# Layer 0's feed-forward: the steps that end a tile queued one to three slots later, and the first tiles of two stages prepared in the stage before

### Which function is being tuned?

```python
# x: (16, 2048, 1024); _layernorm over the last axis
x = x + _layernorm(_L0_attn_ref(_layernorm(x), ...))   # scan over tokens, three projections
x = x + _layernorm(_L0_ffn_ref(_layernorm(x), ...))    # the stage that the change acts on most
x = x + _layernorm(_L1_attn_ref(_layernorm(x), ...))   # ternary weights, attention over 16 heads per token
x = x + _layernorm(_L1_ffn_ref(_layernorm(x), ...))    # low rank, gelu

def bit_linear(x, w):     # act_quant: rounded to 127 steps by the token's largest magnitude
    return einsum('bsd,hd->bsh', act_quant(x), weight_quant(w))   # weight_quant: -1, 0, 1 by the mean magnitude

def _L0_ffn_ref(x, w1, conv_w, conv_b, w2):            # 1024 -> 4096 -> 1024
    h = bit_linear(x, w1)
    h = silu(depthwise_conv1d(h, conv_w, conv_b))      # three taps along the tokens, for each channel
    return bit_linear(h, w2)
```

### What was edited?

The steps of a finished tile stand apart: with the tile's last eighth multiplied down in one slot, its statistics and its scale are queued one slot later, its scaled copy two and its residual sum and store three slots later (`tile_stats`, `tile_scale`, `tile_norm`, `tile_out`). In `normalise` GpSimd's centring comes one slot later than VectorE's statistics, and the small steps at slot 11 and not 10. The turn and the replication of a window's maxima move from slots 1 and 2 to 2 and 3, and the pieces of `scale_up` by one slot. Outside the windows, the first four tiles of the feed-forward are loaded, measured and centred in the last rounds of layer 0's attention, which for it has 8 buffers of its own and shares these four; the mean of the second weight is formed there as well. The first eight tiles of the attention's result are loaded in the last window of layer 1's attention and the first four measured there, and the tail multiplies the second and fourth tile into another PSUM buffer.

```diff
+        if n == 28:
+            for i in range(4):
+                lead.fetch(i, [store[i], store[20 + i]])
+        if n == NT + 1:
+            fw.mean(1, psU[0], ufree[(7, 0)])
...
+        if n >= 30:
+            for i in range(2 * n - 60, 2 * n - 58):
+                lead.normalise(i)
...
+class FfnFront:
+
+    def __init__(self, p, stk, com, dram, x_in):
+        nc = p.nc
+        self.p, self.com, self.dram = p, com, dram
+        self.x_t = x_in.rearrange("(n p) d -> n p d", p=128)
+        self.xs = [sb(stk, nc, "c_xs%d" % i, [128, 1024], F32) for i in range(4)]
...
+    def constants(self):
+        self.p.copy("sync", "c_const", self.cw[:], self.dram["conv_w"][:])
+        self.t_const = self.p.copy("sync", "c_const", self.cb[:], self.dram["conv_b"][:])
+
+    def fetch(self, n, need):
+        self.x_ld[n] = self.p.copy("sync", "c_x%d" % (n % 4), self.xs[n % 4][:], self.x_t[n],
+                                   after=need)
+
+    def normalise(self, i, k=0):
...
+        if i in (0, 2, 4, 6):
+            s = i // 2
+            n = 4 * k + s
+            x = xs[n % 4]
+            bs = bst[n % 2]
+            p.op("vector", lambda E, bs=bs, x=x: E.bn_stats(bs[:, 0, :], x[:, 0:512]),
+                 after=[x_ld[n], aggr_t.get(n - 2)], sig=False)
+            t = p.op("vector", lambda E, bs=bs, x=x: E.bn_stats(bs[:, 1, :], x[:, 512:1024]))
+            t = p.op("vector", lambda E, s=s, bs=bs: E.bn_aggr(m[:, s, :], bs[:]),
+                     after=[t, small_t.get(k - 2)])
+            aggr_t[n] = t
+        if i in (1, 3, 5, 7):
+            s = i // 2
+            n = 4 * k + s
+            x = xs[n % 4]
+            cen_t[n] = p.op("gpsimd", lambda E, s=s, x=x: E.tensor_scalar(
+                x[:], x[:], m[:, s, 0:1], None, ALU.subtract), after=[aggr_t[n]])
+        if i in (3, 5, 7, 9):
+            s = (i - 3) // 2
+            n = 4 * k + s
+            x = xs[n % 4]
+            am_t[n] = p.op("vector", lambda E, s=s, x=x: E.reduce_max(
+                s_[:, 0, s:s + 1], x[:], axis=AX.X, apply_absolute_value=True),
+                after=[cen_t[n], small_t.get(k - 2)])
+        if i == 11:
...
+            small_t[k] = p.op(g, lambda E: E.tensor_tensor(iv, rc, rs, ALU.mult), after=[t])
+
+
...
     def normalise(k, i):
         b = k % 2
...
+        s_ = sm[b]
+        if i <= 11 and k:
+            lead.normalise(i, k)
...
         if g == 7:
-            finish(k, s, t)
-
-    def finish(k, s, t):
+            ended[4 * k + s] = t
+
+    def tile_stats(k, s, t):
         n = 4 * k + s
-        o, v, q = psO[s % 2], pv[n % 2], qs[k % 3]
-        bs = bst[2 + n % 2]
+        o, v, bs = psO[s % 2], pv[n % 2], bst[2 + n % 2]
         p.op("vector", lambda E: E.bn_stats(bs[:, 0, :], o[:, 0:512]),
              after=[t, tl_t.get(n - 2)], sig=False)
         t = p.op("vector", lambda E: E.bn_stats(bs[:, 1, :], o[:, 512:1024]))
-        t = p.op("vector", lambda E: E.bn_aggr(v[:, 0:2], bs[:]), after=[t, tl_t.get(n - 2)])
-        g = "gpsimd"
+        pv_t[n] = p.op("vector", lambda E: E.bn_aggr(v[:, 0:2], bs[:]),
+                       after=[t, tl_t.get(n - 2)])
+
+    def tile_scale(k, s):
+        n = 4 * k + s
+        v, q, g = pv[n % 2], qs[k % 3], "gpsimd"
         t = p.op(g, lambda E: E.tensor_scalar(
             v[:, 2:3], v[:, 1:2], q[:, 4, s:s + 1], 1e-5, ALU.mult, ALU.add),
-            after=[t, qs_t[k], tl_t.get(n - 2)])
+            after=[pv_t[n], qs_t[k], tl_t.get(n - 2)])
         t = p.op(g, lambda E: E.tensor_tensor(
             v[:, 5:6], v[:, 2:3], com.expo[:, 0, 0:1], ALU.pow), after=[t])
         t = p.op(g, lambda E: E.tensor_tensor(
             v[:, 3:4], v[:, 5:6], q[:, 3, s:s + 1], ALU.mult), after=[t])
-        t = p.op(g, lambda E: E.tensor_scalar(
+        pv_t[n] = p.op(g, lambda E: E.tensor_scalar(
             v[:, 4:5], v[:, 0:1], -1.0, v[:, 3:4], ALU.mult, ALU.mult), after=[t])
-        tl_t[n] = p.op("scalar", lambda E: E.activation(
+
+    def tile_norm(k, s):
+        n = 4 * k + s
+        o, v = psO[s % 2], pv[n % 2]
+        tl_t[n] = ps_free["O"][s % 2] = p.op("scalar", lambda E: E.activation(
             tl[:], o[:], AF.Identity, bias=v[:, 4:5], scale=v[:, 3:4]),
-            after=[t, res_t.get(n - 1)])
-        ps_free["O"][s % 2] = tl_t[n]
+            after=[pv_t[n], res_t.get(n - 1)])
+
+    def tile_out(k, s):
+        n = 4 * k + s
         res_t[n] = p.op("gpsimd", lambda E: E.tensor_tensor(
             xr[n % 2][:], tl[:], xr[n % 2][:], ALU.add), after=[tl_t[n], resid[n]])
         store[n] = p.copy("sync", "c_y%d" % (n % 2), y_t[n], xr[n % 2][:], after=[res_t[n]])
         if n + 2 < NT:
             fetch_residual(n + 2)
 
+    ended = {}
     pieces = {}
     for n in range(8):
-        pieces.setdefault(3 + n // 2, []).append(n)
+        pieces.setdefault(4 + n // 2, []).append(n)
     for n in range(8, 32):
-        pieces.setdefault(n - 1, []).append(n)
-
-    for n in range(4):
-        fetch(n)
+        pieces.setdefault(n, []).append(n)
+
     edge_load()
     fw.dst[1] = [w2[:, n, :] for n in range(32)]
-    fw.mean(1, psR, None)
     ring = [spare.bitcast(F32)[:, 1024 * i:1024 * (i + 1)] for i in range(6)]
     rt = [spare[:, 2 * 1024 * 6 + 1024 * i:2 * 1024 * 6 + 1024 * (i + 1)] for i in range(2)]
     stream = fw.run([("round", 1, n) for n in range(32)], ring, [None] * 6, rt, None, [], 1)
     fetch_residual(0)
-    for i in range(32):
+    for i in range(12, 32):
         normalise(0, i)
     edge_k = {}
     for i in range(0, 32, 4):
@@ -960,6 +1008,15 @@
         slot = max(i for i in edge_k if 4 * (g // 2) in edge_k[i])
         first.setdefault(max(2 * g + 3, slot + 1, 12 + 2 * (g // 2) if g < 4 else 0), []).append(g)
     rounding = []
+
+    def number(k, i, d):
+        g = 32 * k + i - d - 47
+        return g // 8 if g >= 0 and g % 8 == 0 and g // 8 < NT else None
+
+    def at_end(k, i, d):
+        n = number(k, i, d)
+        return None if n is None else (n // 4, n % 4)
...
             if k < NWIN:
                 taps(k, i)
+            if at_end(k, i, 1):
+                tile_stats(*at_end(k, i, 1), ended[number(k, i, 1)])
+            if at_end(k, i, 2):
+                tile_norm(*at_end(k, i, 2))
             for n in rounding:
                 settle(*n)
             rounding = [(k - 1, n) for n in pieces.get(i, ()) if 0 <= k - 1 < NWIN]
             for n in rounding:
                 scale_up(*n)
+            if at_end(k, i, 1):
+                tile_scale(*at_end(k, i, 1))
+            if at_end(k, i, 3):
+                tile_out(*at_end(k, i, 3))
             if i >= 8 and 0 <= k - 1 < NWIN:
                 down(k - 1, i - 8)
             if i < 8 and 0 <= k - 2 < NWIN:
@@ -1036,9 +1101,9 @@
             if k == 0 and i == 24:
                 fetch_residual(1)
             if 0 <= k - 1 < NWIN:
-                if i == 1:
+                if i == 2:
                     token_max(k - 1)
-                if i == 2:
+                if i == 3:
                     replicate(k - 1)
...
+    def fetch(self, n, need):
+        self.c_ld[n] = self.p.copy("sync", "o_c%d" % (n % 8), self.cs[n % 8], self.c_t[n], after=need)
+
+    def sums_of(self, n, dump, need=()):
...
+        c, m = cs[n % NCS], sm[k % 3]
+        t1 = p.op("vector", lambda E: E.reduce_max(
+            m[:, 0, s:s + 1], c, axis=AX.X, apply_absolute_value=True),
+            after=[c_ld[n]] + list(need))
+        t2 = p.op("scalar", lambda E: E.activation(
+            dump, c, AF.Square, accum_out=m[:, 1, s:s + 1]),
+            after=[c_ld[n]] + list(need) +
+            ([meas[n - 1][1]] if n else []))
+        meas[n] = [t1, t2]
...
+        if k == NWIN - 1:
+            if i == 0:
+                for n in range(8):
+                    tail.fetch(n, [z_t[4 * k + 3], ctx_t[14], ctx_t[15]])
+            if i in (8, 10, 12, 14):
+                tail.sums_of((i - 8) // 2, zt[0][:].bitcast(BF16), [free["zt"][0]])
...
+    def target(n):
+        return psQ[:].rearrange("p c t -> p (c t)") if n in (1, 3) else psO[:]
+
     def multiply(n, half):
-        t = None
+        t, o = None, target(n)
         for c in range(8):
             t = p.op("tensor", lambda E, c=c: E.matmul(
-                psO[:, 512 * half:512 * (half + 1)], cqT[n % 2][:, c, :],
+                o[:, 512 * half:512 * (half + 1)], cqT[n % 2][:, c, :],
                 wo[:, c, 512 * half:512 * (half + 1)], start=(c == 0), stop=(c == 7)),
-                after=[cqT_t[n], free["O"]], sig=(c == 7))
+                after=[cqT_t[n]] + (free["Q"] if n in (1, 3) else [free["O"]]), sig=(c == 7))
...
-        free["O"] = tl_t[n] = p.op("scalar", lambda E: E.activation(
-            tl[:], psO[:], AF.Identity, bias=v[:, 4:5], scale=v[:, 3:4]),
+        tl_t[n] = p.op("scalar", lambda E: E.activation(
+            tl[:], target(n), AF.Identity, bias=v[:, 4:5], scale=v[:, 3:4]),
             after=[t, x3_t[n - 1] if n else None])
+
+        if n in (1, 3):
```

(147 more changed lines are left out.)

2 lines of the change are left out of this document (removed).

### What did one profiled run look like?

How to read it: one execution, slowest core, us unless ns; L and a number is a source line. 1 busy time by engine, 2 the same in 40 slices (tenths; PEclk the granted TensorE clock), 3 DMA queues, 4 the chain that set the end, 5 groups by cost and what they waited for, 6 DMA issues and landing times.

```text
span 2769.7 us, 34388 instructions; the slowest of 8 cores (2749.7 to 2769.7 us)
## 1 busy us (share of the span) xinstructions
PE 2140.3 (77%) x11460; PEld 1009.6 (36%) x11460; DVE 1907.6 (69%) x3275; ACT 1616.8 (58%) x2462; POOL 1208.9 (44%) x1431
## 2 busy tenths in 40 slices
PE   1776744669898989889887747888889469888885
PEld 0332312324343434344333313444445224333332
DVE  2557656998888887888766753787877554666553
ACT  1565544656464655455476533777778547666654
POOL 4444544135546464646343662222220144555544
PEclk9888876889999999999999968999999589999997
DMA  6576654411010111110143723544444672222111
GB/s 218 183 254 241 236 177 160 152 38 61 31 62 31 61 39 54 38 67 25 51 162 137 265 92 62 106 113 96 103 73 81 155 168 69 100 99 91 69 39 76
DMA packets 155705, 300.30 MB, mean 108 GB/s; under 512 B 77534, under 2 KB 83678, under 8 KB 155532
## 3 DMA queue, kind: packets, MB, share of 16 engines
q1 hardware_dynamic: 142136, 269.78, 31.7%
q10 hardware_dynamic: 7412, 23.09, 2.2%
q0 software_dynamic: 5984, 5.24, 1.3%
HBM read 227.29 MB, written 75.50 MB: 109 GB/s over the span
## 4 chain that ended last, share of the span: by engine, by line
PE 36%; DVE 32%; POOL 12%; ACT 10%; issue 6%; DMA 4%; ACTq 1%; SPq 0%; POOLq 0%; DVEq 0%
PE c_psH L790 8%; PE c_psO L902 5%; PE b_psP L1251 5%; DVE c_cv L805 3%; DVE c_cv L802 3%; POOL c_h2a L1083 3%; PE f_psO L1507 2%; PE a_psY L356 2%; DVE c_w L552 2%; PE b_psP L1272 2%; PE f_psH L1595 2%; ACT c_cv L796 1%; PE f_psQ L1608 1%; DVE c_mxb L834 1%; DVE c_mnb L834 1%
## 5 line engine op out<-in xcount | busy, mean ns | idle before, releaser
L790 PE MATMUL c_psH<-c_xqT,c_w 128*128 128x512 bf16 x2048 | 524.4, 403 | 108.7 <-DVE c_cv L805 107.7
L790 PEld LDWEIGHTS c_psH<-c_xqT,c_w 128*128 128x128 fp8e4 x2048 | 202.5, 102 | 378.1 <-issue 181.7
L802 DVE SCALAR_TENSOR_TENSOR c_cv<-c_psH,c_cw,c_cv 128x510 f32<-128x510 f32 x256 | 189.3, 740 | 162.8 <-ACT c_cv L796 161.7
L796 ACT ACTIVATE c_cv<-c_psH,c_cw 128x512 f32<-128x512 f32 x256 | 174.6, 682 | 211.3 <-PE c_psH L790 210.6
L902 PE MATMUL c_psO<-c_w,c_h2b 128*128 128x512 fp8e4 x1024 | 255.2, 398 | 33.7 <-DVE c_h2b L892 33.7
L902 PE MATMUL c_psO<-c_w,c_h2a 128*128 128x512 fp8e4 x1024 | 248.9, 388 | 0.0
L1312 ACT ACTIVATE b_pr<-b_psS,b_nb,b_scl 128x128 bf16<-128x128 f32 x512 | 192.1, 464 | 92.9 <-DVE b_nb L1308 92.3
L1251 PE MATMUL b_psP<-b_xqT,c_w 128*128 128x512 bf16 x1024 | 236.0, 384 | 4.7 <-DVE b_qg L1262 3.1
L1600 ACT ACTIVATE f_hs<-f_psH,f_b 128x512 bf16<-128x512 f32 x256 | 168.1, 684 | 116.7 <-PE f_psH L1595 116.6
L1083 POOL TENSOR_SCALAR c_h2a<-c_h2a,b_mv 128x1024 f32<-128x1024 f32 x32 | 92.3, 2884 | 313.5 <-DVE b_mv L1081 313.5
L885 ACT ACTIVATE c_ur<-c_uf,cmagic 128x512 f16<-128x512 f32 x256 | 179.8, 711 | 43.2 <-POOL c_uf L877 34.4
(11 more groups left out here) (287 smaller groups left out, 4566.4 us busy)
## 6 DMA issues: line engine op xcount, KB each, us to landing
a_xs<-x SPq DMA_DIRECT2D x32, 512.0 KB, 5.4
x<-a_xs ACTq DMA_DIRECT2D x32, 512.0 KB, 4.6
c_xs<-x SPq DMA_DIRECT2D x32, 512.0 KB, 3.6
c_xr<-x SPq DMA_DIRECT2D x32, 512.0 KB, 3.3
c_h2b<-c_w2t SPq DMA_DIRECT2D x32, 512.0 KB, 3.7
x<-c_xr SPq DMA_DIRECT2D x32, 512.0 KB, 2.6
c_h2a<-x SPq DMA_DIRECT2D x8, 2048.0 KB, 10.2
b_ctx<-b_cx SPq DMA_DIRECT2D x32, 512.0 KB, 4.0
```

What stands on the lines that cost most here:

```text
L790: t = p.op("tensor", lambda E, c=c: E.matmul(h[:], w1[:, c, 128 * i:128 * (i + 1)], xqT[b][:, c, :], start=(c == 0), stop=(c == 7)), after ...
L796: conv_t[(k, i)] = p.op("scalar", lambda E: E.activation(a[:], h[:], AF.Identity, scale=cw[:, 1, i:i + 1]), after=[t, t_const, silu_t.get( ...
L802: t = p.op("vector", lambda E: E.scalar_tensor_tensor(a[:, 1:511], h[:, 0:510], cw[:, 0, i:i + 1], a[:, 1:511], ALU.mult, ALU.add), after= ...
```

### What were the times without the change?

| | before |
|---|---|
| time, median of 3 | 2773.49 us (2771.88 to 2775.11) |
| profiled execution: its own time | 2771.26 us |
| its span in the trace, slowest core | 2769.7 us (cores 2749.7 to 2769.7) |
| busy over the span | TensorE 77%, VectorE 69%, ScalarE 58%, GpSimd 44% |
| feed-forward, 600 to 1430 us: busy | TensorE 738.83 us, VectorE 674.57 us, ScalarE 470.81 us, GpSimd 455.23 us |
| granted TensorE clock there | 0.95 |
| matmuls that replicate a window's scales (line 866, eight times) | first at 593.7 us, last at 1529.3 us |

### What was expected?

TensorE sets the windows' pace, with VectorE remaining as the bound near 120 us. Seven windows give 66 us, stage starts about 18, 12 and perhaps 5; about 100, less 15, gives 2688 us, range 2642 to 2735.

### Faster or slower?

The kernel now needs 5.2% less time.

The changed kernel is faster: the ratio of its time to the time before is 0.9484 (95% interval 0.9468 to 0.9501), medians 2632.68 us against 2774.3 us. In the profiled executions the same core (core 5) went from 2769.7 to 2625.6 us, 144.1 us less.

The account below looks back on a forecast made before the run.

Parts of the forecast that it names:

- this wait: At a tile's end ScalarE waits 5 us for GpSimd's small steps, 21 times, 106.6 us; TensorE then waits for late taps.
- The floor from TensorE's pace: Feed-forward windows: 32 slots of 3.45 us take about 110 us, with turns of tiles and maxima about 114 us.
- The bound from VectorE: Feed-forward windows: VectorE, busy about 110 us of 133.6, lets none get much below 120; a window put at 124 us.
- the stalls that the prediction put on top: In a window's first ten slots, with tokens measured and maxima folded together, VectorE still stalls TensorE; no separate size given.
- The second wait: Where a feed-forward window closes, TensorE waits 4 us for the folded maxima; the change takes this wait out.
- the 20 us that were missing: A window takes 133.6 us against about 114 needed; the difference is stalls, after which the clock falls, mean 0.95.
- The forecast of 18 us at the feed-forward's start: Prepared tiles save about 18 of TensorE's 23.8 us idle there; the barrier comes a few us later behind GpSimd's centring.
- The start of the tail: Second stage start, where TensorE idled 25.4 us: prepared tiles save some 12 us.
- the second PSUM buffer: At the second stage start, the tail: perhaps another 5 us saved.
- 15 us for lengthened stages: Taken off the sum of about 100 us, for work that lengthens the stages before.
- the feed-forward's last window: Bound by its weight stream, it gains nothing.
- a forecast of 86 us: Whole-kernel gain: seven windows 66, stage starts about 18, some 12 and perhaps 5, sum about 100, less 15.

### Why the prediction went the right way and not far enough

**The main cause.** The kernel is 5.2% faster mainly because ScalarE no longer waits, at the end of each token tile, for GpSimd's scale. ScalarE executes in order. Before, the scaled copy of a finished tile stood in its queue in front of the conv step of the next slot, and the copy needs four small steps of GpSimd. ScalarE's timeline of the kernel before shows it: idle for 4.43 us, then the copy, and then at 911.84 the conv step. The matmuls that this step works on, in the first row, began at 906.28 and were done 1.89 us later, so the step came 3.7 us late. At a window's first tile end the wait was longer still, 7.16 us in the last row, and TensorE then stood 4.94 us (below, at 1015.25).

```profile
906.28 1.89 PE L790 MATMUL c_psH<-c_xqT,c_w 128*128 128x512 bf16 x8
...
910.74 1.20 ACT L928 ACTIVATE c_tl<-c_psO,c_pv 128x1024 f32<-128x1024 f32 x1 [4.43 <-POOL c_pv L926]
911.84 0.68 ACT L796 ACTIVATE c_cv<-c_psH,c_cw 128x512 f32<-128x512 f32 x1
...
1011.76 1.20 ACT L928 ACTIVATE c_tl<-c_psO,c_pv 128x1024 f32<-128x1024 f32 x1 [7.16 <-POOL c_pv L926]
```

After, the copy comes two slots behind the last matmul and finds its scale nearly ready:

```profile
873.96 1.21 ACT L976 ACTIVATE c_tl<-c_psO,c_pv 128x1024 f32<-128x1024 f32 x1 [0.63 <-POOL c_pv L970]
875.07 0.68 ACT L836 ACTIVATE c_cv<-c_psH,c_cw 128x512 f32<-128x512 f32 x1
```

The prediction had named this wait. From 700 to 1400 us it came to 106.6 us before and to 18.4 after, and TensorE's wait for the taps to 45.0 and 13.6. A late conv step makes late taps, late taps leave the PSUM bank occupied, and TensorE stands. With all steps of the tile's end put back in the changed kernel, a window of the feed-forward took 132.5 us, against 117.1 changed and 133.7 before; with the copy and the residual sum alone put back it took 129.7 (and the kernel 2731.2 us against 2632.7), with the statistics and the scale alone 120.7. So 12.6 of a window's 16.5 us hang on the place of the copy and of the sum behind it. No run parted these two; with both put back, ScalarE waited 93.5 us in front of the copy and 10.7 us for what stands behind the sum on GpSimd, so the copy is the larger part by the trace, not by a run. The Trainium skill, "PSUM — Partial Sum Buffer", section "Engine vs sequencer instructions", says that the queues of ScalarE, VectorE and GpSimd are strict first in, first out. The timelines above agree: no conv step overtook a waiting copy.

**The floor from TensorE's pace was right.** The prediction worked out 114 us of work for TensorE in a window, from eight matmuls each 1.72 us. After the change TensorE was busy 114.3 us of a window of 117.2, at a clock of 1.00.

**The bound from VectorE was the step that failed.** The prediction said that no window gets much below 120 us and put it at 124, since VectorE is busy about 110 us in a window and would still stall TensorE in its first ten slots. It took 117.1: seven windows gained 115.7 us and not 66. VectorE's 110 us stayed as they were and fitted into 117, at 94% busy. The busy time alone bounds a window at 110 us; the stalls that the prediction put on top rested on no row. The trace of the kernel before spoke against them. In those slots the chain of waits ran through VectorE, but TensorE's timeline has no gap between the gap before the maxima's turn at 978.15 us and one of half a microsecond at 1006.70; the long one, 4.94 us, stood at the tile's end.

```profile
978.15 0.58 PE L848 MATMUL c_psX<-ident,c_mxb 128*128 128x128 bf16 x4 [4.16 <-DVE c_mxb L842]
978.53 3.62 PE L790 MATMUL c_psH<-c_xqT,c_w 128*128 128x512 bf16 x8
...
1006.70 1.89 PE L790 MATMUL c_psH<-c_xqT,c_w 128*128 128x512 bf16 x8 [0.51 <-DVE c_cv L805]
...
1015.25 3.57 PE L790 MATMUL c_psH<-c_xqT,c_w 128*128 128x512 bf16 x8 [4.94 <-DVE c_cv L805]
```

That VectorE matters at all was not wrong. With 8.8 us of idle work added to it in each window, a window grew by 5.9 us, so at 117 us VectorE has little room left; it did not hold a window at 124.

**The second wait was not one of its own.** The prediction named the wait for the folded maxima, 4 us a window, as a second stall. With the turn of the maxima alone put back, TensorE waited only 1.25 us there and a window took 118.2 us, 1.1 more than changed. The other 3 us stayed away with the tile ends apart; that VectorE had carried their delay into the window's close is the likely reason. The move of GpSimd's centring by one slot, put back alone, changed a window by 0.7 us.

**The clock was part of each gap's price.** In a window, TensorE's idle time fell by 10.6 us and its busy time by 5.9. The matmuls behind the two longest gaps ran at about half their usual rate, 3.62 and 3.57 us for eight where 1.89 is usual. The granted clock in them was 0.50, the lower of the two levels (1.2 against 2.4 GHz), right behind gaps of 4.16 and 4.94 us. The rows are of the kernel before: length, busy us of TensorE, weight loads, VectorE, ScalarE and GpSimd, then the clock and DMA.

```profile
978.53:982.00 3.47, 3.47 (x11) 1.23 (x10) 3.37 (x7) 0.00 (x0) 2.46 (x1) 0.50 0.46 151
1015.30:1018.70 3.40, 3.40 (x9) 1.17 (x10) 3.00 (x5) 1.55 (x3) 3.40 (x5) 0.50 0.38 154
```

The prediction counted this in the 20 us that were missing, but gave back only half of them.

**The smaller terms.** The forecast of 18 us at the feed-forward's start was too high: the first matmul up came 10.7 us earlier. Layer 0's attention ended later, since GpSimd now centres tiles between its last residual sums. In GpSimd's timeline of the changed kernel (the last two rows) the last sum, line 406, stands behind a centring, line 636, that waited 2.10 us for VectorE's statistics, and ends at 416.5 us. In the kernel before (the first row) the last two sums ended at 407.4:

```profile
402.78 4.64 POOL L406 TENSOR_TENSOR a_xs<-a_tt,a_xs 128x1024 f32<-128x1024 f32 x2
...
411.32 2.85 POOL L636 TENSOR_SCALAR c_xs<-c_xs,c_mv 128x1024 f32<-128x1024 f32 x1 [2.10 <-DVE c_mv L629]
414.13 2.34 POOL L406 TENSOR_TENSOR a_xs<-a_tt,a_xs 128x1024 f32<-128x1024 f32 x1
```

That the whole shortfall comes from there was not tried. The start of the tail gave 15.4 us (12 forecast) and the stretch behind it, with the second PSUM buffer, 1.6 (5 forecast). The prediction took off 15 us for lengthened stages: layer 1's attention grew by 3.9, and the 9.1 us by which layer 0's attention ended later are already inside the 10.7. Taken together these terms were forecast at 20 us and came to 23.8, so their sum is near the forecast by luck: no single one came out as forecast. No run put the prepared tiles or the second buffer back; their worth is read from the stretches alone. For the feed-forward's last window the prediction forecast nothing; its first and last stretch gave 4.9 together. Against a forecast of 86 us, the windows are 49.7 of the 58 that were missed.

### What carries over to other kernels?

Look at what stands behind a waiting instruction in its engine's queue: a step with a chain across engines in front of it is queued some slots later, so that the work with a deadline passes first. Before a busy engine is called the limit, look for idle gaps of the engine that sets the pace in that very stretch; here VectorE at 82% busy was no limit, and ScalarE at some 55% held everything up. The Trainium skill, "Perfetto Trace Analysis", section "Identifying the Most-Contended Engine", advises to optimize first the engine with the highest occupancy, and judges TensorE by other measures. Among the other engines that was VectorE here, and its busy time did not change (110.1 and 110.3 us) while a window became 16.5 us shorter.

### What did the hardware show that was not expected?

A VectorE instruction can be several times longer without doing more. The minimum over 128x1024 bf16 took 0.68 us at the median and up to 2.85 us. In one of the long cases GpSimd's residual sum ran from 904.13 to 906.93 us, and the minimum, begun at 904.64, ended at 907.48, half a microsecond behind it; this wait counts as VectorE's busy time. The durations (min, median, max in ns; first and last start), VectorE's timeline and then GpSimd's, of the changed kernel:

```profile
L875 DVE TENSOR_TENSOR c_mnb<-c_mnb,c_h2b x60: 674/684/2845, 596.7 to 1392.8; 128x1024 bf16<-128x1024 bf16 x60
...
904.64 2.84 DVE L875 TENSOR_TENSOR c_mnb<-c_mnb,c_h2b 128x1024 bf16<-128x1024 bf16 x1
```

```profile
904.13 2.80 POOL L982 TENSOR_TENSOR c_xr<-c_tl,c_xr 128x1024 f32<-128x1024 f32 x1
```

The Trainium skill, "SBUF — State Buffer", section "🔬 SBUF: two separate sides", describes a port pair that a VectorE instruction with two SBUF inputs and a GpSimd instruction that reads SBUF take in turn, each for its whole length; these two rows agree, since both are such instructions. It may be why the 8.8 us of added VectorE work raised its busy time by only 5.5 us in a window (463.39 us in four windows, against 441.23 in the four of the changed kernel), but no run took GpSimd away to show it.
